# Full-array bf16 products between the batches of the score products in three attention stages

**Trace summary.** One profiled execution on the slowest core, in us unless ns is written; L12 is line 12 of the kernel. 1 busy time (PEld: TensorE's weight loads), 2 busy tenths in 40 slices (PEclk: granted clock), 3 DMA queues, 4 the chain that ended last, 5 costly groups with the idle time before them and its releaser, 6 DMA issues.

```text
span 1024.9 us, 25759 instructions
## 1 busy us (share of the span) xinstructions
PE 842.5 (82%) x11422; PEld 511.8 (50%) x11422; DVE 571.7 (56%) x896; ACT 349.0 (34%) x565; POOL 200.0 (20%) x247
## 2 busy tenths in 40 slices
PE   5776889999889997686772378998999765799998
PEld 3635854445756664343341245675666345344443
DVE  2466339853465557638748863456555654706442
ACT  3223136542523332434331132243333241353431
POOL 2107006651134431000004000014443140000000
PEclk8567569999999997788665578999999875799999
DMA  6020020551300000500440004230000210013000
GB/s 219 3 78 3 3 65 1 188 165 39 106 1 3 3 3 4 184 2 1 166 164 2 2 1 167 68 99 2 2 2 2 95 74 2 22 36 110 21 0 20
DMA packets 22592, 54.46 MB, mean 53 GB/s; under 512 B 4145, under 2 KB 6970, under 8 KB 22226
## 3 DMA queue, kind: packets, MB, share of 16 engines
q1 hardware_dynamic: 22482, 52.82, 15.5%
HBM read 52.19 MB, written 0.62 MB: 52 GB/s over the span
## 4 chain that ended last, share of the span: by engine, by line
PE 66%; DVE 19%; issue 4%; DVEq 3%; ACT 3%; DMA 2%; SPq 1%; POOL 1%; POOLq 0%
PE ps L2341 6%; PE ps L2324 6%; PE ps L1310 5%; PE ps L1277 5%; PE ps L561 5%; PE ps L1225 3%; PE ps L1014 3%; PE ps L993 3%; PE ps L999 3%; PE ps L357 3%; PE ps L403 2%; PE ps L1186 2%; PE ps L1190 2%; PE ps L311 2%; DVE RX L1231 2%
## 5 line engine op out<-in xcount | busy, mean ns | idle before, releaser
L1296 ACT ACTIVATE PTXB<-ps 128x1024 f32<-128x1024 f32 x64 | 65.5, 1024 | 125.3 <-PE ps L1288 63.1
L1231 DVE TENSOR_REDUCE RX<-ps 128x4 f32<-128x1028 f32 x64 | 78.6, 1229 | 46.2 <-PE ps L1225 46.2
L419 POOL TENSOR_TENSOR SHARED<-SCRATCH,CST 128x512 f32<-128x512 f32 x32 | 42.0, 1348 | 191.5 <-DVEq L1979 145.8
L1277 PE MATMUL ps<-SHARED 64*128 64x256 f32 x512 | 72.6, 402 | 2.0 <-ACT PTXB L1296 2.0
L2377 ACT ACTIVATE SHARED<-ps,BIAS 128x512 f32<-128x512 f32 x72 | 49.1, 687 | 61.5 <-PE ps L2341 51.6
L1131 POOL TENSOR_TENSOR SHARED<-SCRATCH 128x512 f32<-128x512 f32 x36 | 50.1, 1410 | 86.3 <-ACT SCRATCH L1049 86.3
L1336 POOL TENSOR_TENSOR SHARED<-SCRATCH,CST 128x1024 f32<-128x1024 f32 x16 | 31.8, 1996 | 172.7 <-DVE SCRATCH L2238 130.2
L2324 PE MATMUL ps<-XN,TURNS 128*128 128x512 f32 x128 | 60.7, 603 | 0.0
L2341 PE MATMUL ps<-SHARED,TURNS 128*128 128x512 f32 x128 | 59.6, 593 | 0.5 <-ACT SHARED L2377 0.5
L1277 PEld LDWEIGHTS ps<-SHARED 64*128 64x128 f32 x512 | 44.7, 186 | 24.2 <-issue 21.5
L369 ACT ACTIVATE SCRATCH<-SCRATCH 128x512 f32<-128x512 f32 x28 | 17.6, 629 | 93.7 <-DVE SCRATCH L379 93.7
(11 more groups left out here) (448 smaller groups left out, 1661.3 us busy)
## 6 DMA issues: line engine op xcount, KB each, us to landing
PTXB<-in_ctx SPq DMA_DIRECT2D x32, 257.0 KB, 2.7
TURNS<-in_l2f_w SPq DMA_DIRECT2D x16, 512.0 KB, 6.7
TURNS<-in_ctx SPq DMA_DIRECT2D x8, 514.0 KB, 4.3
TURNS<-in_ctx_tok SPq DMA_DIRECT2D x8, 512.0 KB, 6.0
TURNS<-in_l3f_w SPq DMA_DIRECT2D x1, 3584.0 KB, 12.6
TURNS<-in_l0f_w SPq DMA_DIRECT2D x2, 1536.0 KB, 7.9
PX<-combine_rows SPq DMA_DIRECT2D x6, 512.0 KB, 4.0
TOK<-combine_rows SPq DMA_DIRECT2D x6, 512.0 KB, 4.9
```

Source lines behind the costliest of these rows:

```text
L419: pool.tensor_tensor(out[:, 4 * t:4 * t + 4, :].rearrange("p b (h q) -> p b h q", h=4), over(tile4(src, t), 2, 4), over(cst("in_four").rea ...
L1231: dve.tensor_reduce(NEGMAX[:, 4 * b:4 * b + 4], ps[:, 0:4, 0:KEYS], AX.X, ALU.max, negate=True).then_inc(sem(n + "_mx"), 1)
L1277: pe.matmul(ps[:, 4 + r, c * 2 * P:(c + 1) * 2 * P], KALL[64 * r:64 * r + 64, b, c * P:(c + 1) * P], QB[64 * r:64 * r + 64, b % 16, :], st ...
L1296: act.activation(PTX[:, b % 2], ps[:, 4:6, :], ACT.Exp).then_inc(sem(n + "_ex"), 1)
```

**Old kernel.**

| what | before |
|---|---|
| median of 3 runs | 1024.61 us |
| profiled execution, its own time | 1026.68 us |
| its span | 1024.9 us |
| PE busy | 842.5 us (82%) |
| PE weight loads busy | 511.8 us (50%) |
| DVE / ACT / POOL busy | 571.7 / 349.0 / 200.0 us |
| mean granted TensorE clock | 0.847 |
| chain that ended last, PE's share | 66%, of it L561 5% |

**Reference program.**

```python
k = _layernorm(k, kln_w, kln_b)
q = _layernorm(q, qln_w, qln_b)
dot = jnp.einsum('bqhs,bkhs->bhqk', q, k) * scale
dot = jnp.where(causal, dot, -jnp.inf)
attn = jax.nn.softmax(dot, axis=-1)
out = jnp.einsum('bhqk,bkhs->bqhs', attn, v).reshape(b, t, e)
return out @ Wo + bo
```

**Change tried.** After each of the first seven batches of a call, TensorE also multiplies a full 128 x 128 bf16 weight with 256 bf16 columns, both out of the constant `SELQ`, into the upper half of one of the score banks, which is not read there.

```diff
+        def spare_product(pe, bank):
+            pe.matmul(ps[:, bank, 2 * P:4 * P], SELQ[:, 0:P], SELQ[:], start=False, stop=True, skip_group_check=True)
+
         def heads_products(pe, masked, other, u, after=None):
...
                     m = pe.matmul(ps[:, g, b * Q:(b + 1) * Q], masked[32 * g:32 * g + 32, n, :],
                                   other[32 * g:32 * g + 32, n * Q:(n + 1) * Q], start=(after is None), stop=True,
                                   skip_group_check=True)
+                if b < 7:
+                    spare_product(pe, b % 4)
             return m
```

**Outcome.** The kernel now needs 5.0% more time.

The changed kernel takes 1075.32 us (median of 4 runs, 1074.24 to 1077.49), the kernel before 1023.77 us (4 runs); the ratio is 1.0496, 95% interval 1.0474 to 1.0518. The profiled execution took 1074.24 us, its span is 1072.5 us against 1024.9.

What follows compares the result with a forecast made beforehand. The prediction took the score products to be bound by their weight loads, their calls on the chain of waits at 1.2 GHz; 112 added products at 0.23 us net gave +26 us, so 1050 us, range 1018 to 1066.

Steps and rivals of the forecast that it cites:

- The step that failed: Score products: the next batch's first loads can hide under each added product, leaving 0.23 us net each, 112 x 0.23 = +26 us.
- The upper bound of that step: Score products: with no hiding of the next batch's loads, each added product costs 0.37 us, +41 us in all.
- The 0.86 us that the prediction gave to L1821: Change from column tiles to full array: L1821's columns need 0.86 us, but L1827 follows 1.02 us after its start.
- The place: All sixteen score-product calls lie whole on the chain of waits, 3.67 us each in the gated attention; additions move the end.
- The clock: In the stretches of the score products the granted clock is 0.50 (1.2 GHz), and the additions mostly don't lift it.
- One ground: Cross attention of layer 2: full-array and four-column-tile products filled 4.07 of 5 us, yet the clock stayed at 0.50.
- The other: Gated attention: the added columns fill less than half of a call, so the clock is mostly not lifted.
- The price of the other side: With the clock lifted, a gated call takes about 2.7 us instead of 3.67; kernel near 1008 us, 16 us faster.
- The prediction's strongest rival: Additions lift the clock in the gated attention, partly elsewhere: near 1008 us; chance of faster by over 0.3%: 0.18.

**Why the prediction was wrong.**

The prediction said that all sixteen calls of the score products lie on the chain of waits, that the clock mostly stays at half, and that each of the 112 added products costs 0.23 us net: +26 us, 1050 us, at most 1066. The direction was forecast, with 0.77 on slower. The size was wrong: 1075.32 us was measured, 51.55 us more than before.

**Main cause.** A full-array product between products on row groups makes TensorE change over to the whole array and back. The main cause of the 51.55 us is this switch together with the unhidden columns: 0.48 us a product at a granted clock of 0.50, made of 0.213 us of columns and 0.265 us that are paid once for each switch. Three runs give the same split. The step of the first attention, from VectorE's one read of the scores to the next, took 9.33 us before and 12.68 after. With 32 columns instead of 256 it took 11.37 us, 0.187 us less a product, exactly the 224 columns. With all seven in one place the step grew by 1.75 us, which is 7 x 0.213 + 0.26. With two in each place it took 14.18 us: the second product of a place added 0.21 us. Put on one of the four row groups, the same products cost 2.4 us in all, not clear of noise.

**The step that failed** is the estimate of 0.23 us net, "the next batch's first loads can hide under the added product". Nothing hides there: the row-group loads of the changed kernel stand still 0.22 us behind each full-array load, and none of that gap is left when the product sits on one row group. The loads of the score products do overlap, but with products on other row groups. The upper bound of that step, 0.37 us with no hiding, was too low as well: it counted the way into the full array once (0.16 us) and not that the eight row-group records, cut off from those of the next batch, then take 0.58 us instead of about 0.43 ((3.67 - 0.65) / 7 from the call before). The rows that the prediction read held a hint of the way back: the full-array transpose L1846 gives way to products on column tiles 0.40 us after its start. The 0.86 us that the prediction gave to L1821 (eight records of 257 columns, four at a time, at 1.2 GHz) stand for two cycles a column. By that the 128 columns of L1846 need 0.21 us, an estimate, and 0.19 us were left for the way back. The sum had no term for it.

**The place** was right for fifteen of the sixteen calls. The first gated call was not on the chain before: it ran from 91.70 to 93.69 us at full clock, beside VectorE's L870, which stands on the chain there. With the added products it took 5.3 us (105.05 to 110.36) and came onto the chain, so VectorE's read of its scores lay 2.9 us later, a little less than the 3.35 us of the other calls.

**The clock.** That the additions would mostly not lift it came out: granted 0.50 over 62 us of the gated attention with PE busy 92%, and of the sixteen calls only the first gated one had any batch at 1.00, as before. The grounds for it do not carry, so part of this was luck. One ground was a stretch of the cross attention of layer 2, 490 to 495 us, busy with full-array products at 0.50. Ten us later the same stage had 1.00 in the kernel before (us, busy us, clock, DMA share, GB/s):

```profile
505.00:510.00 5.00, 2.90 (x51) 1.00 0.12 45
```

The other was that the added columns fill less than half of a call. The same products gathered in one block of 1.6 us a call did bring 1.00 in several gated calls. Twice the products, spread between the batches, left the gated calls behind the first at 0.50 and had 1.00 in one call of the last attention. What the chip looks at was not isolated; only the outcomes of these arrangements are known, each from one profiled execution. The Trainium skill ("TensorE: Matmul & The Clock Gate", section "What's actually happening") says that "activity releases the throttle". Here no release followed in 62 us with PE busy 92% of them; for this kernel the measurement decides.

**The price of the other side** was wrong too. The prediction's strongest rival was that the additions lift the clock; a call would then take 2.7 us, and the kernel would end near 1008 us. That is no more than the plain call at full clock, 1.99 us, and seven times the 0.107 us of 256 columns, with nothing for the switch. The first five batches of the first gated call ran at 1.00 and took 0.57 us each, so such a call would take 4.4 us, more than the plain call at half clock (3.67 us). A further plain batch took (1.99 - 0.42) / 7 = 0.22 us there, so an added product cost about 0.35 us, 0.24 us of it beyond its columns: the full clock took little off the switch. Even a full release of the clock, by itself, would have left these score products slower. Of the 16 us that the rival was to save, the calls made 8 x 0.97 = 7.8 us, the rest was not worked out, and 1008 us lay outside the stated range, which began at 1018.

The sum closes within a few us: 16 x 3.35 = 53.6 against 51.55 measured. In the two profiled executions, whose spans lie 47.6 us apart, the first attention gives 13.3, the gated attention 26.5 and the last 13.5 us. Of these 53.3 us, 7.7 are won back between the gated and the last attention, and 2.0 are lost behind the last. The largest piece, 4.4 us, lies in one place: at 631.6 us the kernel before stood still for 3.15 us and went on at half clock, and the changed one stood still there for 1.51 us and stayed at full clock. Whether this belongs to the change or to the single execution was not followed up.

**What to carry to other kernels.**

Price a product by the part of the array that it takes: between products on row groups, one on the same kind of tile rides along almost free (9.66 against 9.33 us on a step with seven of them, 0.05 us each), a full-array one costs its columns plus a switch of 0.265 us at 1.2 GHz. If full-array work must go in, put it in one block, not between batches (+18.0 instead of +51.55 us; by its measured step at half clock it would be +28, and a higher clock in several gated calls gave most of the difference). And before paying for a higher clock, work out the new pattern's time at the full clock from a stretch that already has it. If that is above the old pattern at half clock, the higher clock can only be repaid by the other products of the stage. Here these were too few, by an estimate from the chain before: 1.9 us of other TensorE work for two gated calls, which would give back 0.5 us a call, against 0.7 us lost.

**What the runs showed of the hardware.**

- Products on one row group and on the others overlap in loads and in columns: 256 extra columns in every batch of 0.43 us cost 0.05 us. The Trainium skill ("TensorE: Matmul & The Clock Gate", section "Why this matters for your kernels") says that products with small contraction in distinct row groups run concurrently; the trace of the kernel with the added products on one row group agrees, with 0.48 us for a batch and its added product of 256 columns.
- A row-group load did not start while a full-array product streamed (a gap of 0.22 us for one product, 0.41 us for two), while a second full-array product's load hid behind the first. Whether it is the change of tile or the use of all rows that costs the fixed 0.265 us was not tried.
- The granted clock fell from 1.00 to 0.50 in the middle of a call in which PE was busy without a pause (eight row-group records in 0.42 us until 107.33, in 0.65 from 107.89). PE had been busy nearly all the time since 100.51 us and idle for 5.3 us before that.
- With seven full-array products in a row the clock stood at 1.00 in several gated calls and at 0.50 in the first and the last attention. With fourteen a call, two at a time, it was 0.50 for the 70 us of the gated attention behind its first call, and 1.00 in one of the four calls of the last attention. Why one arrangement raised it in one place and not in another stays open.
